# Layer 1's mixture of experts in 22 joined chunks, with the gates applied to the hidden values

**Trace summary.** The page is one execution under the profiler, slowest core; times in us unless marked ns, Lnnn a source line. Parts: engine busy times, 40 slices in busy tenths (PEclk is TensorE's granted clock), DMA queues, the critical chain, the costliest instruction groups (busy, mean ns, idle before and its releaser), DMA issues. The chain is left out here.

```text
span 346.4 us, 7092 instructions; the slowest of 8 cores (342.8 to 346.4 us)
## 1 busy us (share of the span) xinstructions
PE 310.3 (90%) x2488; PEld 246.5 (71%) x2506; DVE 259.1 (75%) x568; ACT 176.3 (51%) x390; POOL 174.1 (50%) x177
## 2 busy tenths in 40 slices
PE   7998799989979978989898989789989899889994
PEld 2576699986779736749798889446655566479994
DVE  3668888894699589975499995666688767469986
ACT  1565677652463658627766534125452355445631
POOL 1199805280453569111434965579824750166850
PEclk9899999999999999999999999999999999999998
DMA  7959602563000092025154000370000000360000
GB/s 184 271 157 252 163 2 62 213 176 106 2 0 3 7 312 106 3 66 209 45 227 141 1 2 0 115 297 2 3 3 0 2 2 2 105 256 5 1 2 30
DMA packets 12094, 30.60 MB, mean 88 GB/s; under 512 B 4118, under 2 KB 7963, under 8 KB 10140
## 3 DMA queue, kind: packets, MB, share of 16 engines
q1 hardware_dynamic: 12060, 30.16, 27.3%
HBM read 29.89 MB, written 0.26 MB: 87 GB/s over the span
## 5 line engine op out<-in xcount | busy, mean ns | idle before, releaser
L129 DVE TENSOR_TENSOR moe_wl<-moe_raw,moe_wh 128x768 fp32r<-128x768 f32 x39 | 42.8, 1105 | 8.0 <-ACT moe_wh L121 8.0
L121 ACT CAST moe_wh<-moe_raw 128x768 fp32r<-128x768 f32 x47 | 39.1, 839 | 6.4 <-PE L1moe_psY L2474 6.4
L2398 POOL TENSOR_TENSOR L1moe_hl<-L1moe_hf,L1moe_hh 128x256 fp32r<-128x256 f32 (+1 forms) x24 | 20.2, 843 | 30.8 <-ACT L1moe_hh L2777 30.3
L1528 ACT ACTIVATE L_pT<-L_psE 128x1024 f32<-128x1024 f32 x20 | 20.5, 1025 | 27.6 <-PE L_psE L1492 27.6
L1507 DVE TENSOR_REDUCE L_mxp<-L_psS 128x8 f32<-128x1024 f32 (+2 forms) x24 | 24.6, 1039 | 6.1 <-PE L_psS L1483 5.9
L547 POOL TENSOR_TENSOR moe_wl<-moe_raw,moe_wh 128x1024 fp32r<-128x1024 f32 x9 | 21.5, 2383 | 10.7 <-ACT moe_wh L537 10.1
L2458 PE MATMUL L1moe_psGU<-L1in_xh,moe_wh 128*128 128x256 f32 (+1 forms) x96 | 20.0, 290 | 4.2 <-issue 2.7
L537 POOL CAST moe_wh<-moe_raw 128x1024 fp32r<-128x1024 f32 x9 | 11.7, 1311 | 19.7 <-PE l_psY L704 19.7
L129 POOL TENSOR_TENSOR moe_wl<-moe_raw,moe_wh 128x768 fp32r<-128x768 f32 x10 | 18.5, 1846 | 2.8 <-DVE L3moe_hl L2398 2.5
L2458 PE MATMUL L1moe_psGU<-L1in_xh,moe_wl 128*128 128x256 f32 (+1 forms) x96 | 19.1, 280 | 0.0
L2458 PE MATMUL L1moe_psGU<-L1in_xl,moe_wh 128*128 128x256 f32 (+1 forms) x96 | 18.9, 280 | 0.0
(11 more groups left out here) (485 smaller groups left out, 1044.6 us busy)
## 6 DMA issues: line engine op xcount, KB each, us to landing
moe_raw<-in_L_pack SPq DMA_DIRECT2D x15, 1152.0 KB, 7.9
moe_raw<-in_L_attn SPq DMA_DIRECT2D x12, 512.0 KB, 6.4
moe_raw<-in_L_pack SPq DMA_DIRECT2D x2, 768.0 KB, 5.2
x<-in_x SPq DMA_DIRECT2D x1, 256.0 KB, 3.3
w_L1q<-in_L_xattn_Wq SPq DMA_DIRECT2D x1, 256.0 KB
w_L1d<-in_L_xattn_Wkv_dca SPq DMA_DIRECT2D x1, 256.0 KB
w_L1o<-in_L_xattn_Wo SPq DMA_DIRECT2D x1, 256.0 KB
w_L2q<-in_L_xattn_Wq SPq DMA_DIRECT2D x1, 256.0 KB
```

Source lines behind the costliest of these rows:

```text
L121: copy(self.c.wh[:, s], self.c.raw[:, s]).then_inc(self.s_hi, 1)
L129: ops.tensor_tensor(self.c.wl[:, s], self.c.raw[:, s], self.c.wh[:, s].bitcast(F32), ALU.subtract).then_inc(self.s_lo, 1)
L1528: nc.scalar.activation(pT[m % 2][:], psE[:], ACT.Exp, scale=SCALE).then_inc(s_ex, 1)
L2398: ops.tensor_tensor(hl[u % SETS][ch][0:rows, :], hf[m % NB][0:rows, :], hh[u % SETS][ch][0:rows, :].bitcast(F32), ALU.subtract).then_inc(s ...
```

**Old kernel.**

| | before |
|---|---|
| time, median of 2 runs | 346.68 us (346.43 to 346.94) |
| the profiled execution | 348.44 us, span of its slowest core 346.4 us |
| PE (TensorE matmul) busy | 310.3 us, 90% |
| DVE (VectorE) busy | 259.1 us, 75% |
| ACT (ScalarE) busy | 176.3 us, 51% |
| POOL (GpSimd) busy | 174.1 us, 50% |

**Computes.**

```python
# 16 experts, hidden width 176, top 6
scores = softmax(h @ gate_w.T)
topk_w, topk_idx = top_k(scores, 6)
cw = zeros(T, 16).at[token, topk_idx].add(topk_w)
for e in range(16):
    out = (silu(h @ w_gate[e].T) * (h @ w_up[e].T)) @ w_down[e].T
    y = y + cw[:, e:e+1] * out
```

**Modification.** Layer 1 gets a function of its own, `joined_moe`. The 16 experts' 176 hidden rows are laid one after another and cut into 22 chunks of 128 rows, each one piece of weights. The gates are split into high and low, turned, and spread by a matmul with a selector, so that each hidden row meets its expert's gate; VectorE multiplies the hidden values by them ahead of the down product. All down products are summed in one pair of banks, which is added to x once. VectorE subtracts for the low parts of the hidden values and for piece 5 of the weights, GpSimd for the pieces from 6 on.

```diff
-    c.rings = {"L0": MoeWeights(c, "L0", 8, 2), "L1": MoeWeights(c, "L1", 24, 5),
+    c.rings = {"L0": MoeWeights(c, "L0", 8, 2), "L1": MoeWeights(c, "L1", 22, 5),
...
+    c.gate_sel = c.sb("gate_sel", [32, 176])
...
+def joined_moe(c, name, inp, E, TOP, after):
+    LOOK, NEXT = 4, 2
+    SG, HF, SETS, GU = 4, 6, 3, 4
+    DVE_FIRST = (5,)
...
+        sg = [sb(f"sg{p}", [P, T]) for p in range(SG)]
+        hf = [sb(f"hf{p}", [P, T]) for p in range(HF)]
+        hh = [sb(f"hh{p}", [P, T], F32R) for p in range(SETS)]
+        hl = [sb(f"hl{p}", [P, T], F32R) for p in range(SETS)]
+        psGU = [ps(f"psGU{p}", [P, 2, T]) for p in range(GU)]
+        psY = [ps(f"psY{t}", [P, 2, DM]) for t in range(B)]
+        psKV = [ps(f"psKV{b}", [P, 2, DM]) for b in range(B)]
+        turned = [psGU[GU - B + b][:, 0, :] for b in range(B)]
+        logits = [psY[b][:, 0, 0:E] for b in range(B)]
+        gates = [psKV[b][:, 0, :] for b in range(B)]
...
+                def gate_up(u):
+                    pe.wait_ge(ring.s_hi, u + 1)
+                    pe.wait_ge(ring.s_lo, u + 1)
+                    wait(pe, s_h, u - GU + 1)
...
+                def turn_gates():
+                    pe.wait_ge(s_cw, 1)
+                    pe.wait_ge(s_lc, 1)
+                    for b in range(B):
+                        last = nc.tensor.transpose(psY[0][0:2 * E, 0, b * P:(b + 1) * P], parts[:, b, :].bitcast(F32), c.ident[:])
+                    last.then_inc(s_ct, 1)
+                def spread_gates(u):
+                    pe.wait_ge(s_rows, 1)
+                    if u == 0:
+                        pe.wait_ge(s_sel, 1)
+                    wait(pe, following.s_vc, min(u + 1, B))
+                    wait(pe, s_hs, u - 1)
+                    mm(gates[u % 2], sel[:, u * P:(u + 1) * P], rows[:], start=True, stop=True).then_inc(s_g, 1)
+                def down(u):
+                    if u == 0:
+                        pe.wait_ge(s_lc, B)
+                    pe.wait_ge(s_hh, u + 1)
+                    pe.wait_ge(s_hl, u + 1)
+                    passes = ((hh, c.wh), (hl, c.wh), (hh, c.wl))
+                    for t in range(B):
+                        for k, (a, b) in enumerate(passes):
+                            last = mm(psY[t][:, 0, :], a[u % SETS][:, t * P:(t + 1) * P], unit_w(b, u, 2 * KC * P, DM),
+                                      start=u == k == 0, stop=u == U - 1 and k == 2, skip_group_check=True)
+                        if u == U - 1:
+                            last.then_inc(s_end, 1)
+                    if u < U - 1:
+                        last.then_inc(s_y, 1)
+                gate_up(0)
+                route()
+                gate_up(1)
+                gate_up(2)
+                following.pe_K(pe, psKV[1], 1)
+                for b in range(B):
+                    following.pe_V(pe, psKV[b], b)
+                turn_gates()
+                gate_up(3)
+                for u in range(NEXT):
+                    spread_gates(u)
+                for u in range(U):
+                    if u + LOOK < U:
+                        gate_up(u + LOOK)
+                    if u + NEXT < U:
+                        spread_gates(u + NEXT)
+                    down(u)
+                c.pe_keep_clock(psGU[U % GU][:].rearrange("p b d -> p (b d)"), 5)
+            @block.vector
+            def _(dve):
+                v = nc.vector
...
+                def hidden(u):
+                    wait(dve, s_u, u + 1)
+                    wait(dve, s_sg, u + 1)
+                    wait(dve, s_hl, u - HF + 1)
+                    v.tensor_tensor(hf[u % HF][:], sg[u % SG][:], psGU[u % GU][:, 1, :], ALU.mult).then_inc(s_h, 1)
+                def gated(u):
+                    wait(dve, s_g, u + 1)
+                    wait(dve, s_h, u + 1)
+                    a = hf[u % HF][:]
+                    v.tensor_tensor(a, a, gates[u % 2], ALU.mult).then_inc(s_hs, 1)
+                def rest(u):
+                    dve.wait_ge(s_hh, u + 1)
+                    wait(dve, s_y, u - SETS + 1)
+                    v.tensor_tensor(hl[u % SETS][:], hf[u % HF][:], hh[u % SETS][:].bitcast(F32), ALU.subtract).then_inc(s_hl, 1)
...
+                for j in DVE_FIRST:
+                    low(j)
+                dve.wait_ge(s_lc, B)
+                link(v.tensor_reduce(col[:], lg[:], AX.X, ALU.max))
+                v.tensor_tensor(tmp[:], lg[:], bc(col[:], 2, E), ALU.subtract).then_inc(s_d, 1)
+                dve.wait_ge(s_e, 1)
+                link(v.tensor_reduce(col[:], key[:], AX.X, ALU.add))
+                link(v.reciprocal(col[:], col[:]))
+                link(v.tensor_tensor(val[:], key[:], bc(col[:], 2, E), ALU.mult))
+                ranks(val)
+                link(v.tensor_tensor(cw[:], val[:], rank[:], ALU.mult))
+                link(v.tensor_copy(parts[:, :, 0:E], cw[:]))
+                v.tensor_tensor(parts[:, :, E:], cw[:], parts[:, :, 0:E].bitcast(F32), ALU.subtract).then_inc(s_cw, 1)
+                for u in range(LOOK - 1):
+                    hidden(u)
+                gated(0)
+                hidden(LOOK - 1)
+                gated(1)
+                rest(0)
+                for u in range(U):
+                    if u + LOOK < U:
+                        hidden(u + LOOK)
+                    if u + NEXT < U:
+                        gated(u + NEXT)
+                    if u + 1 < U:
+                        rest(u + 1)
+                    if u == 3:
+                        rt.dve_reduce(dve)
+                    if u == 5:
+                        rt.dve_fill(dve)
+                for t in range(B):
+                    dve.wait_ge(s_end, t + 1)
+                    xb = c.x[:, t, :]
+                    v.tensor_tensor(xb, xb, psY[t][:, 0, :], ALU.add).then_inc(s_x, 1)
+            @block.gpsimd
+            def _(pool):
+                nc.gpsimd.memset(cmp_[:], 0.0).then_inc(s_z, 1)
+                for b in late:
+                    inp.pool_rstd(pool, b)
+                pool.wait_ge(c.s_late, c.n_late)
+                nc.gpsimd.tensor_copy(sel[:].rearrange("p (g i) -> p g i", i=16), bc(c.gate_sel[:], 2, 16)).then_inc(s_sel, 1)
+                pool.wait_ge(ring.s_lo, 6)
+                for j in range(6, 9):
+                    ring.pool_low(pool, j)
+                for u in range(U):
+                    if 9 <= u + 7 < U:
+                        ring.pool_low(pool, u + 7)
+                    if u in (8, 10):
+                        kr.pool_rotate(pool, (u - 8) // 2)
+                    if u in (12, 14):
+                        following.sh.pool_ones(pool, (u - 12) // 2)
+                c.pool_clear(pool)
+            @block.scalar
+            def _(act):
+                for b in range(B):
+                    inp.act_high(act, b, turned[b])
+                    if b not in late:
+                        inp.act_exact(act, b, turned[b])
+                for b in late:
+                    inp.act_exact(act, b, turned[b])
+                ring.act_high(act, 5)
+                following.act_K(act, psKV[0], 0)
+                for b in range(B):
+                    act.wait_ge(s_lg, b + 1)
+                    nc.scalar.copy(lg[:, b, :], logits[b]).then_inc(s_lc, 1)
+                act.wait_ge(s_d, 1)
...
+                def silu(u):
+                    act.wait_ge(s_u, u + 1)
+                    wait(act, s_h, u - SG + 1)
+                    nc.scalar.activation(sg[u % SG][:], psGU[u % GU][:, 0, :], ACT.Silu).then_inc(s_sg, 1)
+                def high(u):
+                    act.wait_ge(s_hs, u + 1)
+                    wait(act, s_y, u - SETS + 1)
+                    nc.scalar.copy(hh[u % SETS][:], hf[u % HF][:]).then_inc(s_hh, 1)
+                nc.scalar.preload_act_table_set("silu_and_others")
+                ring.act_high(act, 6)
+                silu(0)
+                silu(1)
+                ring.act_high(act, 7)
+                following.act_K(act, psKV[1], 1)
+                silu(2)
+                for b in range(B):
+                    following.act_V(act, psKV[b], b)
+                act.wait_ge(s_ct, 1)
+                nc.scalar.copy(rows[:], psY[0][0:2 * E, 0, :]).then_inc(s_rows, 1)
+                silu(3)
+                high(0)
+                ring.act_high(act, 8)
+                high(1)
+                for u in range(U):
+                    if u + LOOK < U:
+                        silu(u + LOOK)
+                    if 9 <= u + 7 < U:
+                        wait(act, s_y, u - 1)
+                        ring.act_high(act, u + 7)
+                    if u + NEXT < U:
+                        high(u + NEXT)
+                    if u == 4:
+                        rt.act_functions(act)
+                nc.scalar.preload_act_table_set("natural_log_exp_and_others")
...
-            c.run(lambda: moe(c, "L1", inp, 16, 6, 2, [(0, P), (P, P), (2 * P, 64 + rest)],
```

(152 more changed lines are left out.)

**Effect.** Run time went up by 3.1%.

| | before | after |
|---|---|---|
| time, median | 346.83 us (346.34 to 348.66, 10 runs) | 358.32 us (355.62 to 364.65, 11 runs) |
| ratio to before | | 1.0311, 95% interval 1.0275 to 1.0346 |
| span of the slowest core | 346.4 us | 356.8 us |
| spans of all cores | 342.8 to 346.4 us | 350.6 to 356.8 us |

The kernel became 3.1% slower. The ratios leave disturbed runs out and the medians do not, so between kernels the ratio is what counts.

What follows compares the result with a forecast made beforehand. TensorE was taken to have little spare in layer 1. Savings of 3.3 us work, 4 of waits and 1.3 at the end sum to 8.6; less 3.7 for GpSimd and 0.5 for handoffs, net 4.4: 342.3 us, range 338.0 to 346.5.

Steps and rivals of the forecast that it cites:

- 19 gate-spreading matmuls for 2.2 us: TensorE in layer 1 after the first down product: 19 matmuls that spread the gates were counted as 2.2 us of work.
- 3.3 us of work: TensorE after layer 1's first down product: full chunks need 41.5 us of work instead of 44.8, 3.3 less.
- The gate chain: Ahead of layer 1's first down: VectorE's gate work fits beside keys and values, so that down starts near 167.5 us again.
- Four of five microseconds of TensorE's waits: Layer 1 after the first down: VectorE has less to do, so 4 of about 5 us of TensorE's old waits go.
- GpSimd was to fall behind and cost 3.7 us: Two key rotations between GpSimd's low parts make TensorE wait about 1.2 us, then 2.5 us: 3.7 us back.
- Two additions fewer at the end, for 1.3 us: End of layer 1: only two additions follow the last matmul instead of four, worth 1.3 us.
- The way to the other side: Strongest slower case: rotations cost 4.6 us, low parts slow to 2.2, gate chain delays first down 3 us; ends at 348.

**Why the prediction was wrong.**

The prediction was 342.3 us (338.0 to 346.5), 1.3% faster; measured were 358.3, 3.1% slower. Its direction and its range were both missed. Two causes were behind it, 7.4 and 5.4 us by the runs that took them away, and the prediction allowed for neither.

**The main cause: GpSimd held VectorE up, at four points on the path to TensorE.** While a large GpSimd instruction that reads the on-chip memory ran, certain short instructions of VectorE there did not finish: 1.55 and 1.74 us for 32 elements a row, 1.80 us for a multiplication of four. With GpSimd made to wait until the gates were split, and nothing else changed, the first two took 0.18 and 0.19, and the kernel 355.1 us (ratio to the kernel before 1.0216 instead of 1.0311). The Trainium skill says under "SBUF — State Buffer", section "Who interferes with whom", that the two engines share a pair of ports, and that an instruction which needs the pair holds it to its end while one of the other engine that needs it stands still. These durations agree. In the changed kernel TensorE waited 2.07 us for the normalised values behind GpSimd's copy of the selector, 1.97 for the gates, and 1.91 and 1.37 for chunks that stood behind the rotation tables. On six of eight cores the clock then went from 2.4 to 1.2 GHz behind one or two of these waits. On the slowest core it did so once, for about 10 us, and the stretch from the first gate/up matmul to the first down product took 17.0 us against 13.9 on a core that kept its clock, and 12.0 before. With the selector copied after the normalisation, the tables made near the gates as in the kernel before, and GpSimd's low parts held back until then, the four waits were gone and the kernel took 350.7 us: the ratio to before fell from 1.0311 to 1.0099, some 7.4 us, the low clock's share included. A new wait of 2.56 us for the keys is in that figure, since the order on ScalarE changed with it.

**The term of the sum that failed by itself: 19 gate-spreading matmuls for 2.2 us.** The prediction priced the matmul that spreads the gates like its neighbours, 0.117 us. It has 32 rows where they have 128, and it cost 2.63 - 2.22 = 0.41 us more than that in each chunk, so the 19 that follow the first down product took 10.0 us. Padded with zeros to 128 rows it cost 0.12 us and the chunk 2.26. The Trainium skill says under "TensorEngine Tiling (Array Packing)", section "Key Properties", that a change of tiling mode drains the engine; the gaps before and after the 32-row matmul agree. The 7.8 us more are over twice the 3.3 us of work that the prediction expected the joined chunks to save. Before, the 48-row matmuls stood between full ones too, in each unit of 36 + 24 matmuls; the 0.2 us idle behind them, which the prediction left out as a wait, may be part of the same price, but no run changed it. Once the four waits were gone, the padding took the ratio from 1.0099 to 0.9944, 5.4 us; with them still there it gave only 3 us, because TensorE then waited longer for the same held-up VectorE.

**The gate chain was to fit beside the keys and values, so that the first down product comes as early as before: failed.** The chain was judged by durations of before, in which GpSimd happened to be idle at these moments. On a core that kept its clock the first down product came 4.0 us later, 2.1 of them from the late normalised values and 1.9 from the gates; on the slowest the second part was 5.0. The chain itself would have fitted: with GpSimd quiet the stretch up to the first down product took 11.7 to 11.8 us at full clock.

**Four of five microseconds of TensorE's waits were to go: failed.** 4.5 us of waits stood in the loop, of a new kind: 1.91, 1.37, 0.54, 0.47 and 0.21 on a core that kept its clock. VectorE's share of busy time between the first and the last down product had fallen there, from 79% to 66%, but its free time is no measure of when it may use the memory.

**GpSimd was to fall behind and cost 3.7 us: failed the other way.** TensorE never waited for a low part in the changed kernel. A rotation took 0.91 + 1.18 + 0.74 = 2.8 us instead of 4.6, and the step of 2.63 us left GpSimd more room than the assumed 2.2. With the step at 2.26 us, in the kernel with both causes removed, TensorE waited for weights once, 0.7 us for a high part. The prediction watched GpSimd's own lateness and not what its activity does to VectorE.

**Two additions fewer at the end, for 1.3 us: near.** The stretch from the start of the last down product to the end of the span is 1.1 us shorter.

**The way to the other side** was given as 348 us, from rotations at 4.6 us, low parts at 2.2 and a first down product 3 us late. The rotations got shorter and low parts took 1.8 to 2.1. A late first down product did come, but the prediction named no cause for it, and the late start of the layer, the matmul shape and the clock were not in it.

With the four waits removed and the selector padded the kernel took 345.6 us, 0.6% under the one before, and from the first to the last down product 47.1 us instead of 49.3, so the reasoning on the joined chunks was right in sign. The forecast of 1.3% is not reached even then: 3.7 us of waits stay in the loop, and the two largest (1.10 and 0.90 us) are again VectorE held up by GpSimd.

What stays open is how much of the 358.3 us is the low clock alone. By the ratio the kernel is 10.8 us over before, while the core that kept its clock lost 7.7, which would leave some 3 us. In the same execution the slowest core, with one low stretch, took 3.1 + 0.9 = 4.0 us more than that core in the two parts of the layer where it was low. No run separated it cleanly: with dummy matmuls in two of the waits the clock stayed up behind these two, but six cores had a low stretch behind an earlier wait.

**What to carry to other kernels.**

Before work is moved to GpSimd, list what VectorE does in the same microseconds: an instruction of 0.2 us in a dependent chain can cost a whole GpSimd instruction, so let short chains on the path end first. Smaller pieces for GpSimd at these points should help too, but no run here tried them. A small matmul between full ones should have their shape: zero rows cost nothing here, and 32 rows instead of 128 cost 0.37 us each time. And a saving in TensorE's steady step is only worth having when what feeds it comes earlier too; when the selector was padded alone, the larger part of the 7.0 us went into waits and the clock behind them.

**What the runs showed of the hardware.**

- A 32-row matmul among 128-row ones made the chunk 0.37 us longer than the same matmul padded to 128 rows (2.63 and 2.26 us), with no wait recorded at it.
- Beside a GpSimd subtraction of 1.8 us, a VectorE multiplication of four elements a row took 1.80 us, and a subtraction of 256 with both inputs in the on-chip memory 2.02 instead of 0.42. The product of hidden values with gates, whose second input is in the accumulation banks, stayed at 0.41 to 0.42 us.
- About 2 us of TensorE idle time was followed by 1.2 GHz (a granted clock of 0.50) on some cores and not on others of the same execution, and a low stretch of about 10 us made the part from the first gate/up matmul to the first down product 3.1 us longer.
